# Contiguous stationary operands for the Walsh-Hadamard steps of a fused spectral kernel

### Which function is being tuned?

```python
# layer 0: Fourier layer, GELU, group norm (GROUPS = 32)
x_spec = jnp.fft.irfft2(out_ft, s=(H, W), axes=(-2, -1))      # 16 x 16 modes, two corners, mixed over channels
x_loc = jnp.einsum('oi,bixy->boxy', conv_w, x) + conv_b[None, :, None, None]
h = jax.nn.gelu(x_spec + x_loc + x, approximate=False)
# ... group norm, scale and shift ...
# layer 1: Walsh-Hadamard transform, channel mixing, soft threshold, inverse transform
f = fwht(fwht(x, axis=-1), axis=-2)
f = jnp.einsum('oc,bchw->bohw', Wq, f)
f = jnp.sign(f) * jnp.maximum(jnp.abs(f) - T, 0.0)
y = ifwht(ifwht(f, axis=-1), axis=-2)
return y + x
```

### What was edited?

Two buffers get another layout. `gathered` was [P, 4, row, channel] and is [P, 4, channel, row]; `along_h` was [P, sum/difference, channel, H] and is [P, sum/difference, channel, even/odd, H/2]. The matrix products then load rows with step 1 where they had step 2, and the writes of ScalarE and VectorE step over the same elements in the same order with other addresses.

```diff
-        gathered = sb("gathered", [P, 2 * 2, P, 2])
+        gathered = sb("gathered", [P, 2 * 2, 2, P])
...
-        along_h = sb("along_h", [P, 2, 2, H])
+        along_h = sb("along_h", [P, 2, 2, 2, HL])
...
-                                    rows_of = mixed[:, 2 * t + f, o, :] if i == 0 else gathered[:, 2 * t + f, :, o]
+                                    rows_of = mixed[:, 2 * t + f, o, :] if i == 0 else gathered[:, 2 * t + f, o, :]
...
-                                                   along_h[:, s, o, r::2], k["wht_full"][:, :],
+                                                   along_h[:, s, o, r, :], k["wht_full"][:, :],
...
                             pairs = mixed[:, :, 2 * step + 2:2 * step + 4, :].rearrange("p m o r -> p m r o")
-                            act.activation(gathered[:, :, :, :], pairs, ACT.Copy).then_inc(step_gathered, 1)
+                            act.activation(gathered.rearrange("p m o r -> p m r o"), pairs, ACT.Copy).then_inc(step_gathered, 1)
...
-                        second = halves_of("inv_h")[:, :, 1]
-                        dve.tensor_tensor(along_h[:, 0], first_t[:, :, :], second, ALU.add)
-                        dve.tensor_tensor(along_h[:, 1], first_t[:, :, :], second, ALU.subtract
+                        one = first_t.rearrange("p o (q r) -> p o q r", r=2)
+                        second = halves_of("inv_h")[:, :, 1].rearrange("p o (q r) -> p o q r", r=2)
+                        put = along_h.rearrange("p s o r q -> p s o q r")
+                        dve.tensor_tensor(put[:, 0], one, second, ALU.add)
+                        dve.tensor_tensor(put[:, 1], one, second, ALU.subtract
                                           ).then_inc(copied[SLOT_OF["inv_h"]], 1)
```

More of the change, by code:

```diff
@@ L432, in images @@
             t.rearrange("p (f q) -> p f q", f=2)
-            for t in (gathered.rearrange("p m r o -> p (m r o)"), sign.rearrange("p s q -> p (s q)").bitcast(FP32),
+            for t in (gathered.rearrange("p m o r -> p (m o r)"), sign.rearrange("p s q -> p (s q)").bitcast(FP32),
                       soft[:, 0].rearrange("p o f w -> p (o f w)"))]
```

### Where does the old version spend its time?

One profiled execution on the slowest core, in us unless ns is written; L12 is line 12 of the kernel. 1 busy time (PEld: TensorE's weight loads), 2 busy tenths in 40 slices (PEclk: granted clock), 3 DMA queues, 4 the chain that ended last, 5 costly groups with the idle time before them and its releaser, 6 DMA issues.

```text
span 970.8 us, 19536 instructions; the slowest of 8 cores (961.8 to 970.8 us)
## 1 busy us (share of the span) xinstructions
PE 790.3 (81%) x8340; PEld 658.0 (68%) x8340; DVE 503.5 (52%) x690; ACT 577.2 (59%) x695; POOL 298.2 (31%) x196
## 2 busy tenths in 40 slices
PE   3539896220796998899999998887998899999996
PEld 1215445110432997899999997532997899999995
DVE  0011321000287475577777774197565577777775
ACT  0102113110275993788888884366984888888883
POOL 0000000000000000577777775000000677777774
PEclk9859897675699898899999998898998999999999
DMA  8949779805295685055555557594674145455555
GB/s 257 323 153 294 259 250 316 281 17 177 60 324 166 270 315 175 23 174 171 149 160 171 156 151 241 165 315 173 281 314 142 44 153 173 142 165 170 159 171 175
DMA packets 59061, 188.64 MB, mean 194 GB/s; under 512 B 9696, under 2 KB 11872, under 8 KB 53856
## 3 DMA queue, kind: packets, MB, share of 16 engines
q1 hardware_dynamic: 55296, 169.27, 54.1%
q10 hardware_dynamic: 3680, 18.12, 5.9%
HBM read 119.47 MB, written 67.90 MB: 193 GB/s over the span
## 4 chain that ended last, share of the span: by engine, by line
PE 64%; DMA 5%; DVE 3%; ACT 2%; issue 2%; ACTq 0%; SPq 0%; DVEq 0%
PE psum L696 13%; PE psum L721 13%; PE psum L712 12%; PE psum L681 11%; PE psum L703 6%; PE psum L632 4%; PE psum L642 2%; DMA gathered<-x_conv 2%; PE psum L617 2%; DMA kept<-mixed_modes 1%; DMA xin<-x_conv 1%; ACT image L733 1%; DVE along_w L915 1%; ACT along_w L798 1%; DVE resid L862 1%
## 5 line engine op out<-in xcount | busy, mean ns | idle before, releaser
L833 POOL TENSOR_TENSOR soft<-soft,sign 128x1024 f32<-128x1024 f32 x64 | 137.4, 2147 | 657.7 <-ACT soft L802 657.7
L522 POOL TENSOR_TENSOR freq<-soft 128x512 f32<-128x512 f32 x128 | 160.6, 1275 | 5.0
L721 PE MATMUL psum<-wht_full,along_h 128*128 128x128 f32 x1024 | 133.7, 285 | 8.5 <-DVE along_h L937 8.5
L721 PEld LDWEIGHTS psum<-wht_full,along_h 128*128 128x128 f32 x1024 | 127.6, 199 | 9.9 <-issue 9.6
L696 PEld LDWEIGHTS psum<-wht_full,gathered 128*128 128x128 f32 x992 | 130.6, 202 | 5.2
L696 PE MATMUL psum<-wht_full,gathered 128*128 128x128 f32 x992 | 130.1, 286 | 0.0
L712 PE MATMUL psum<-wht_full,freq 128*128 128x128 f32 x1024 | 126.7, 277 | 0.1
L681 PE MATMUL psum<-mix,image 128*128 128x128 f32 x1024 | 119.6, 281 | 5.8 <-ACT image L733 5.1
L681 PEld LDWEIGHTS psum<-mix,image 128*128 128x128 f32 x1024 | 118.9, 198 | 6.3 <-issue 5.2
L712 PEld LDWEIGHTS psum<-wht_full,freq 128*128 128x128 f32 x1024 | 121.0, 194 | 0.5 <-issue 0.4
L909 DVE TENSOR_TENSOR soft<-psum,thr 128x1024 f32<-128x1024 f32 x64 | 78.4, 1225 | 74.5 <-ACT psum L794 74.5
(11 more groups left out here) (67 smaller groups left out, 794.5 us busy)
## 6 DMA issues: line engine op xcount, KB each, us to landing
image<-x_modes SPq DMA_DIRECT2D x16, 2048.0 KB, 16.2
resid<-normed SPq DMA_DIRECT2D x126, 256.0 KB, 3.9
y<-resid SPq DMA_DIRECT2D x63, 512.0 KB, 4.6
normed<-image SPq DMA_DIRECT2D x12, 2048.0 KB, 7.0
xin<-x_conv SPq DMA_DIRECT2D x40, 512.0 KB, 8.4
image<-mode_w ACTq DMA_DIRECT2D x8, 2048.0 KB, 31.9
gathered<-x_conv SPq DMA_DIRECT2D x8, 512.0 KB, 9.6
sign<-x_conv SPq DMA_DIRECT2D x8, 512.0 KB, 8.3
```

What stands on the lines that cost most here:

```text
L522: engine.tensor_tensor(freq[:, i % 2, s], part[:, :, 0], part[:, :, 1], op).then_inc(freq_made, 1)
L721: mm = pe.matmul(psum[:, bank + o, W * r + P * s:W * r + P * s + P], along_h[:, s, o, r::2], k["wht_full"][:, :], start=True, stop=True)
L833: pool.tensor_tensor(part, part, sign[:, i % 2, :], ALU.mult).then_inc(soft_made, 1)
```

### How fast was the old version?

| | before |
|---|---|
| time, median of 3 runs | 973.4 us |
| profiled execution, its own time | 972.71 us |
| its span on the slowest core | 970.8 us |
| TensorE busy (matmul) | 790.3 us, 81% |
| TensorE weight load busy | 658.0 us, 68% |
| VectorE busy | 503.5 us, 52% |
| ScalarE busy | 577.2 us, 59% |
| GpSimd busy | 298.2 us, 31% |
| share of the chain that ended last on TensorE | 64% |

### What was expected?

TensorE was taken to bound the transform stage. The 973.4 us before, less 11.3 us for contiguous loads, with nothing added for the changed writes, gave 962.1 us, predicted as 962 us, range 958 to 974 us.

### What happened to the run time?

New time over old: 1.028, so slower.

| | before | after |
|---|---|---|
| time, median of 4 runs | 973.22 us | 1000.96 us |
| ratio after/before | | 1.028, 95% interval 1.026 to 1.031 |
| profiled execution, its own time | 972.71 us | 999.34 us |
| its span on the slowest core | 970.8 us | 997.3 us |
| median span of the two groups of four cores | 968.0 and 967.3 us | 991.9 and 990.7 us |

A forecast was written before the change was run, and what follows sets the result against it.

The forecast's parts named there:

- What bounds the steps: Transform stage: TensorE is busy through all 40 us read at full clock, the other engines have slack; its savings shorten the time.
- The saving: TensorE's gathered and along_h groups, 62 and 64, each fall 0.09 us from 1.88 to 1.79 us: 11.3 us in all.
- The writes: ScalarE's gather and VectorE's two additions: same elements and order, writes in runs 512 bytes apart; cost unknown, none in the sum.
- room of about 0.5 us: Extra writing time taken as free for gather and additions, after the shorter step takes some 0.1 us of each margin.
- Two margins: Time from writer's end to TensorE's load that needs it: 0.57 us after the second addition, 0.73 us after the gather.
- The way to the other side: Scattered writes double both VectorE additions; each of 64 steps grows 0.7 us, to 1018 us; slower by over 2%: chance 0.09.

### Why was the prediction wrong?

It said 962 us, in a range of 958 to 974, and the kernel took 1001 us against 973 us before, 2.8% slower.

- **What bounds the steps.** Said: TensorE, all the time, at full clock. Right for the kernel before: its chain of waits in the steps holds TensorE alone, 6.467 us a turn (from one gather to the next).
- **The saving.** Said: the 0.09 us by which two of TensorE's groups exceed the third comes from the stepped operands, 11.3 us in all. Right: with all operands loaded contiguously and no stepped write the turn fell to 6.283 us, 0.184 us less, 11.5 us in 62 to 64 turns (that kernel's output is another one). With `along_h` alone in the new layout, written in line, it fell to 6.367 us.
- **The writes.** Said: the new writes land in runs 512 bytes apart, part of their cost is unknown, they have room of about 0.5 us, and the sum leaves them out. This is the step that failed, and the main cause of the outcome. In the order in which they are written there are no runs: each element lands in the other of two planes 512 bytes apart. That made ScalarE's gather 2.07 us for 1.12, and VectorE's two additions 1.09 and 1.08 us for 0.69 and 0.68. Counted from their start, the gather ends 0.94 us later and the second addition 0.71 us later (1.99 us for 1.28, as the two overlap), both above the room. That the stepped writes are the cause for the additions is shown by going through the same elements in the order of the output, which brought them to 0.69 us with the same buffer. That it isn't the distance of 512 bytes is shown by 528, 544 and 576 bytes, which were as slow. For the gather the other order moved the jump from the writes to the reads, and it stayed at 2.05 us. With its old layout and old order it took 1.12 us in every run. That its jumps and not the form of its pattern cost it the time is likely, not shown.
- **Two margins, each taken by itself.** The prediction compared the gather with its own load and the additions with theirs. But the gather stands ahead of the copy `first_t` on ScalarE, and the additions wait for `first_t`. So the two delays meet. With the gather's layout alone the turn was 6.576 us (0.11 over before), where ScalarE's own round sets it; with the additions' alone 6.640 us (0.17 over), where the loop TensorE, first_t, additions, TensorE sets it; with both 6.83 us (0.36 over), more than the sum of the two, and the chain of waits then runs through the gather, first_t and both additions. Some 60 such turns are 22 us; on core 5 the two stretches of steps grew by 10.2 and 10.6 us.
- **The way to the other side.** Named: additions at twice their time, 1018 us. Its mechanism, additions that end after TensorE could start, was right, but half of the cause, and a result slower by over 2% had a chance of only 0.09. Their time grew by 58%, not 100%, which alone costs 0.17 us a turn; the slow gather, which that rival left out, brought it to 0.36.

The steps are not the whole of it. The median span of each group of four cores grew by 23 to 24 us. Of that the two stretches of steps hold 21.4 us (mean of the cores), and 3.4 us more lie between the last gather and the end, which took 27.5 to 29.0 us on the eight cores before and 31.1 to 32.8 us after. There, in the last steps, TensorE waits outright for first_t and the additions, 2.75 us at a time where it waited 2.1. The granted clock also fell from 1.00 to 0.50 there (from 2.4 to 1.2 GHz) for at least 3.4 us on all eight cores, after TensorE had been idle for 1.8 us or more, where before it fell for as long on three. How much of the 3.4 us is the additions' and how much the clock's, no run separates.

What isn't settled: why the time of the slowest core grew by 27.7 us. In the profiled executions it is not the same core, core 5 before (970.8 us) and core 0 after (997.3 us). Core 0 was the fastest before (961.8 us), and grew by 20.1 us in the steps, 5.3 behind the last gather, 5.8 between its two images and 4.4 ahead of its first gather; the last two no run explains.

### What carries over to other kernels?

A layout that makes a load contiguous moves the step to the write that fills it: cost the writer by its order of elements, not by its count, and choose the loop order so that the writes are adjacent and the reads step by little (a step of 8 bytes was free in VectorE's additions, one of 1024 was not in ScalarE's gather). When a rearrangement jumps at every element on one side whatever the order, leave the step on the weight load: there it cost 0.09 us a turn, on ScalarE it made the gather 0.94 us longer. Here that is the kernel with `along_h` alone in the new layout, written in line: 6.367 us a turn against 6.467, and 5.8 us less on cores at like clock. And test a slack along the whole loop of engines, with all slowed operations in it at once: here first_t stood behind the gather on ScalarE and handed its delay on to the additions, and 0.11 and 0.17 us apiece became 0.36 together.

### What was not expected of the hardware?

- A step at each element costs a copy on ScalarE as much whether it is in the writes (512 bytes, 2.07 us) or in the reads (1024 bytes, 2.05 us), for 1024 elements that take 1.12 us when read in pairs and written in line. The next instruction starts 0.21 us before the end of the copy with stepped writes, and 0.10 us before the end of the one with stepped reads.
- VectorE's sum and difference, read at a step of 8 bytes from SBUF and PSUM and written in line, take 0.69 and 0.68 us, the same as with contiguous reads.
- TensorE's loads of a stationary operand at a step of 8 bytes show 196 ns for 192, and the group of 16 takes 1.88 us for 1.79: a cost of 5%, far below that of stepped writes.
- TensorE can show 40.00 of 40 us busy and still wait: with the gather's layout alone the weight loads fell to 37.33 us. The row is of core 4 of that kernel, the busy time of PE, PEld, DVE, ACT and POOL, then clock and DMA:

```profile
880.00:920.00 40.00, 40.00 (x319) 37.33 (x318) 29.20 (x31) 38.18 (x37) 28.33 (x19) 1.00 0.52 159
```

The busy time of the weight loads (39.03 us in the kernel before), and the idle time of 0.36 us ahead of one in every turn, told of the wait; the matmul column did not.
